# Silu on ScalarE in place of sigmoid and a product, in the output gates of a four-layer kernel

## The edit

ScalarE applies Silu to `g_out` in place. The product on VectorE (layers 0 to 2) and the one on GpSimd (layer 3) are gone; `xn` is no longer written by the gate, and in layer 3 ScalarE itself raises the semaphore that VectorE waits on.

```diff
--- before.py
+++ after.py
@@ -993,11 +993,10 @@
         def gate_scalar(act, layer):
 
             act.wait_ge(mix_ready, layer + 1)
-            act.activation(xn[:, :, :], g_out[:, :, :], ACT.Sigmoid).then_inc(mix_sigmoid, 1)
+            act.activation(g_out[:, :, :], g_out[:, :, :], ACT.Silu).then_inc(mix_sigmoid, 1)
 
         def gate_silu_vector(dve, step, layer):
             dve.wait_ge(mix_sigmoid, layer + 1)
-            step(dve.tensor_tensor(g_out[:, :, :], g_out[:, :, :], xn[:, :, :], ALU.mult))
 
         def mix_vector(dve, step, layer, s_of):
 
@@ -2255,14 +2254,7 @@
 
         def experts3_gate_scalar(act, b):
             act.wait_ge(f3_reduced, BT * b + BT)
-            act.activation(xn[:, BT * b:BT * b + BT, :], g_out[:, BT * b:BT * b + BT, :], ACT.Sigmoid).then_inc(mix_sigmoid, 1)
-
-        def experts3_gate_gpsimd(pool):
-            for b in range(BATCH):
-                tiles = slice(BT * b, BT * b + BT)
-
-                pool.wait_ge(mix_sigmoid, 3 + b + 1)
-                pool.tensor_tensor(g_out[:, tiles, :], g_out[:, tiles, :], xn[:, tiles, :], ALU.mult).then_inc(f3_silu, 1)
+            act.activation(g_out[:, BT * b:BT * b + BT, :], g_out[:, BT * b:BT * b + BT, :], ACT.Silu).then_inc(f3_silu, 1)
 
         def experts3_vector(dve, tiles):
             chosen = picks[:, 0:TILES * 8].rearrange("p (t e) -> p t e", e=8)
@@ -2384,7 +2376,6 @@
             set_stacks(pool, 1)
             project_gpsimd(pool, 1)
             attend_gpsimd(pool, 1, range(GROUPS + 3), iter(()), [0] * (GROUPS + 3))
-            experts3_gate_gpsimd(pool)
 
         @block.scalar
         def _(act):
```

## The program it belongs to

```python
x = L0_attn_X
xn = _layernorm(x, axis=-1)
s = _L0_attn_ref(xn, ...)                 # retention
g = _silu(_L0_ffn_ref(xn, ...))           # experts, silu(z) = z * sigmoid(z)
x = x + s * g
xn = _layernorm(x, axis=-1)
s = _L1_attn_ref(xn, ...)                 # softmax attention
g = _silu(_L1_ffn_ref(xn, ...))
x = x + s * g
xn = _layernorm(x, axis=-1)
s = _L2_attn_ref(xn, ...)                 # gated recurrence
g = _silu(_L2_ffn_ref(xn, ...))
x = x + s * g
xn = _layernorm(x, axis=-1)
s = _L3_attn_ref(xn, ...)                 # softmax attention
g = _silu(_L3_ffn_ref(xn, ...))
x = x + s * g
return x
```

## The kernel as it stood

| | before |
|---|---|
| time, median of 3 runs (lowest to highest) | 981.22 us (980.23 to 983.42) |
| the profiled execution: time, span | 982.23 us, 980.5 us |
| mean granted clock of TensorE, share of full speed | 0.856 |
| busy: TensorE, VectorE, ScalarE, GpSimd | 76%, 64%, 45%, 32% |
| chain that ended last: TensorE, VectorE, ScalarE, GpSimd, issue | 54%, 20%, 7%, 6%, 6% |

### One profiled run, no edit

The page is one execution under the profiler, slowest core; times in us unless marked ns, Lnnn a source line. Parts: engine busy times, 40 slices in busy tenths (PEclk is TensorE's granted clock), DMA queues, the critical chain, the costliest instruction groups (busy, mean ns, idle before and its releaser), DMA issues.

```text
span 980.5 us, 17855 instructions
## 1 busy us (share of the span) xinstructions
PE 748.6 (76%) x6120; PEld 501.4 (51%) x6121; DVE 629.0 (64%) x1090; ACT 440.3 (45%) x959; POOL 309.5 (32%) x454
## 2 busy tenths in 40 slices
PE   4769787616477998999977358886955589999984
PEld 4347544314247996555546234873744355555432
DVE  3622456696962444888854764336596978888588
ACT  3312222232125574777765151545424147777653
POOL 2422254541770102555201284147702111111011
PEclk9879999956767999999985588987675769999998
DMA  9954000001642221333150012521700842221001
GB/s 333 332 158 140 27 17 13 13 16 65 177 175 68 80 58 41 85 82 82 46 119 1 14 37 78 148 77 43 201 6 16 215 138 60 59 58 39 2 0 43
DMA packets 73459, 82.46 MB, mean 84 GB/s; under 512 B 11200, under 2 KB 57024, under 8 KB 73152
## 3 DMA queue, kind: packets, MB, share of 16 engines
q1 hardware_dynamic: 65888, 64.22, 22.7%
q0 software_dynamic: 7520, 17.58, 6.0%
HBM read 47.30 MB, written 34.08 MB: 83 GB/s over the span
## 4 chain that ended last, share of the span: by engine, by line
PE 54%; DVE 20%; ACT 7%; POOL 6%; issue 6%; DMA 4%; SPq 2%; ACTq 0%; DVEq 0%; POOLq 0%
PE banks L1412 8%; PE banks L1365 6%; POOL rows_in L816 5%; PE banks L1741 4%; PE banks L1337 4%; PE banks L1748 3%; PE banks L903 2%; PE banks L385 2%; PE banks L2253 2%; PE banks L1875 2%; PE banks L1882 2%; PE banks L1387 2%; PE banks L2051 2%; DVE arena L1941 2%; PE banks L911 1%
## 5 line engine op out<-in xcount | busy, mean ns | idle before, releaser
L1525 DVE TENSOR_REDUCE arena<-banks 128x1 f32<-128x384 f32 (+3 forms) x352 | 205.6, 637 | 46.8 <-PE banks L1345 43.9
L1621 ACT ACTIVATE arena<-banks 128x512 f32<-128x512 f32 x320 | 176.8, 598 | 86.9 <-PE banks L1387 78.0
L1337 PE MATMUL banks<-arena 56*128 56x384 bf16 (+3 forms) x512 | 133.5, 326 | 24.3 <-DMA arena<-k_rows 11.6
L1365 PE MATMUL banks<-arena 56*128 56x384 bf16 (+3 forms) x512 | 120.4, 306 | 14.5 <-DMA arena<-arena 5.9
L816 POOL DMA_INDIRECT rows_in<-xn,slots x80 | 84.4, 1056 | 82.3 <-DVE slots L768 43.1
L1342 PE MATMUL banks<-masks 64*128 64x128 bf16 (+2 forms) x352 | 91.9, 261 | 0.0
L1412 PE MATMUL banks<-arena 128*18 128x512 f32 (+3 forms) x1024 | 88.4, 440 | 0.0
L827 POOL DMA_INDIRECT arena<-rows_out,slots x80 | 80.6, 1008 | 23.4 <-issue 21.5
L1387 PE MATMUL banks<-masks 64*128 64x256 bf16 (+1 forms) x320 | 80.0, 250 | 0.0
L1365 PEld LDWEIGHTS banks<-arena 56*128 56x128 bf16 x512 | 41.8, 94 | 73.5 <-ACT arena L1621 50.7
L1345 PE MATMUL banks<-masks 64*128 64x64 bf16 (+2 forms) x352 | 74.9, 213 | 0.0
(11 more groups left out here) (292 smaller groups left out, 1655.8 us busy)
## 6 DMA issues: line engine op xcount, KB each, us to landing
arena<-q_rows SPq DMA_DIRECT2D x32, 224.0 KB
arena<-k_rows SPq DMA_DIRECT2D x32, 224.0 KB
rows_out<-arena POOLq DMA_DIRECT2D x22, 256.0 KB, 2.7
arena<-in_L_ffn_W SPq DMA_DIRECT2D x16, 256.0 KB, 3.1
rows_in<-zeros SPq DMA_DIRECT2D x1, 3072.0 KB, 18.0
q_rows<-arena SPq DMA_DIRECT2D x8, 384.0 KB, 5.9
k_rows<-arena SPq DMA_DIRECT2D x8, 384.0 KB, 5.9
arena<-rows_in SPq DMA_DIRECT2D x12, 256.0 KB, 3.1
```

The source lines that it names most:

```text
L1337: pe.matmul(banks[:, bank, g * length:(g + 1) * length], stack_q[rows_at, h, qt * P:(qt + 1) * P], stack_k[rows_at, h, 0:length], start=(g ...
L1365: pe.matmul(banks[:, bank, col:col + SEQ - kt * P], stack_k[rows_at, h, kt * P:(kt + 1) * P], stack_q[rows_at, h, kt * P:SEQ], start=start ...
L1525: dve.tensor_reduce(neg_max[:, st.t % 2, first:first + heads, qt], banks[:, bank, 0:heads * length].rearrange("p (g l) -> p g l", g=heads) ...
L1621: act.activation(to, scores, ACT.Exp).then_inc(at_exp, 1)
```

## Expected

The prediction took VectorE's in-order chain to set the end where the change acts, each join waiting for its gate. Layers 0 to 3 summed as 2.28 + 0 + 1.1 + 1.06 = 4.4 us, giving 976.8 us, range 973.5 to 980.2.

## On the chip

The edit hardly moved the run time (-0.45%).

| | before | after |
|---|---|---|
| time, median of 13 runs (lowest to highest) | 981.07 us (979.18 to 983.42) | 976.95 us (972.28 to 980.58) |
| the profiled execution: time, span | 982.23 us, 980.5 us | 978.88 us, 977.2 us |
| mean granted clock of TensorE in that execution | 0.856 | 0.854 |

The ratio after to before is 0.9955, with a 95% interval of 0.9942 to 0.9969: 3.0 to 5.7 us of 981.07, and 4.4 us at the ratio itself. The table's medians differ by 4.1 us.

A forecast was written before the change was run, and what follows sets the result against it.

The forecast's parts named there:

- Layer 0: the full product, 2.28 us: Between the group norm's last product and the first join, VectorE's product ran with no wait on either side: 2.28 us gained.
- The table load costs nothing: At layer 0's gate, even a 1.28 us load behind the sum ends before VectorE comes free: no extra load on the path.
- Silu costs what sigmoid costs: At the gate on ScalarE, Silu was assumed to cost what sigmoid does; layer 0's gate function takes 1.91 us.
- Layer 1: nothing: The join waits for TensorE anyway, after 1.38 us idle; dropping the product only lengthens that wait: 0.
- Layer 2: 1.1 us forecast, 0.96 measured: The product hides most of the first transposes; the join can begin near 734.75 in place of 735.87: about 1.1 us.
- Layer 3: 1.06 us forecast, 1.07 measured: VectorE's join beside GpSimd's last product took 1.75 us against 0.69 in layer 1; without GpSimd, 1.06 us back on the tail.
- the strongest way to slower: Shifted stages meet a lower granted clock: 0.84 for 0.856 over TensorE's 54% of the chain, costing 10 us; slower 0.07.

## Afterwards

### Why the prediction was right

**The main cause.** The change made the kernel faster by 4.4 us (ratio 0.9955, interval 0.9942 to 0.9969; medians 981.07 and 976.95 us). VectorE's product stood on the chain that sets the end in layer 0 (2.3 us) and partly in layer 2 (1.0 us), and in layer 3 GpSimd's last product held up a join of VectorE (1.07 us). With the products put back in layers 0 and 2 alone the kernel took 980.31 us, 3.4 us more; with layer 3 alone changed it took 980.45 us, 1.1 us less than the 981.54 us measured beside it. The parts, 3.4 and 1.1 us, add up to the whole within their noise of about 1 us each. The interval of the 1.1 us (ratio 0.9977 to 1.0003) reaches no change, so that part rests on its row: the join took 0.68 us in place of 1.75.

**Layer 0: the full product, 2.28 us.** Forecast from a product that ran back to back between the group norm and the first join. The time between those two fell by 2.31 us. It passed through: the executions profiled before and after were 2.90 us apart at that join, 0.6 us of it from further ahead, and still 2.86 us apart at layer 1's gate, nearly 300 us later.

**The table load costs nothing.** Forecast, because another load had run in ScalarE's idle time ahead of its function. In the changed kernel the loads of layers 0 and 2 ran at 194.43 and 712.65, while Silu itself began at 202.23 and 721.03, when its input was ready. ScalarE's busy time grew by these two loads, and neither of them is on the chain that ended last. They are new because layers 0 and 2 use sigmoid ahead of the gate, so the kernel before had its table in place there; layer 1's gate, behind an exponential, has a load in both kernels. The Trainium skill, "ScalarE activation tables: per-element evaluation and per-set limits", section "What a function is on this engine", prices the change of table set at one load of 1283 ns, and the 1283 ns of each load in the trace agree.

**Silu costs what sigmoid costs.** Assumed, and so: 1,910 ns against 1,911 ns for 2,048 columns, 630 ns against 630 ns for 512. The same section of the Trainium skill states that with the same operands the instruction costs the same whichever table is read; these durations agree.

**Layer 1: nothing.** Forecast, because VectorE's join there waited 1.38 us for TensorE with the product in place. Without it the wait was 4.04 us. With the product put back in layer 1 alone the kernel took 977.07 us, the changed kernel's time, and the wait was 1.85 us. A product of 2.28 us that fits in a wait was worth nothing.

**Layer 2: 1.1 us forecast, 0.96 measured.** The forecast was that the product hid most of the first transposes on TensorE. The step was right and its size a little high: a quarter of the sixteen transposes' 3.67 us, 0.92 us, and 0.14 us for the handover were counted up to the join's start, 1.06 us. It took 1.22 us, of which the first four transposes are 1.13 us on the chain.

**Layer 3: 1.06 us forecast, 1.07 measured.** The forecast read this from one slow instruction, 1.75 us where its like took 0.69, beside a GpSimd product. That the neighbour was the reason was an inference then. A GpSimd product put back beside it, into a tile that nobody reads, made the join 1.75 us again, though no engine waits for that product. GpSimd's product lost time there too: it started 0.11 us after a VectorE operation of 0.69 us had started, and took 1.71 us where another of its shape took 1.27 us beside a reduction. The slow join ended 0.54 us after GpSimd's product did. This looks like each waiting for the other in turn, which no run here tests by itself. The Trainium skill, "SBUF — State Buffer", section "Who interferes with whom", states that a VectorE instruction with two SBUF inputs contends with a GpSimd instruction that reads SBUF, and that a reduction does not; this case's rows agree on both. A reduction of VectorE that ran beside a GpSimd product in layer 3 before the change took 1.92 us, and the same one took 1.92 us after it, with GpSimd idle.

**The granted clock of TensorE.** The prediction named a mean of 0.84 in place of 0.856, for 10 us, as the strongest way to slower. It did not come: the profiled execution had 0.854. But the clock did move about 1 us in the two traces: eight transposes in layer 1 took 1.09 and 1.12 us in groups of four after, at a granted clock of 0.52, and 0.63 and 0.66 us before, at 0.84. A kernel whose first three layers were those of before showed 1.11 us for the second group, so this can come without the change. Another 1.0 us between the norm and the expert part of layer 3 was not traced to a row, so its cause stays open.

The clock may also have taken part in the measured difference. Its median was 0.857 over the 13 runs of the changed kernel and 0.854 over the 25 runs of before taken beside the experiments, means 0.858 and 0.854. A straight line through the runs of one kernel, before or after, gives about 4 us less for 0.01 more clock. By this estimate a little over 1 us of the measured gain may have come with the clock, whether by chance or by the change, and some 3.3 us would stand at an equal clock. The 4.3 us of the three places are read between neighbouring rows and do not hang on this. The mechanism of the forecast held; that its 976.8 us lies within 0.2 us of the median, where single runs spread over 8 us, is partly luck.

### What to carry to other kernels

Price a removed instruction by the gap between the work ahead of it and the work behind it, not by its own time: of three equal products of 2.28 us, one was worth 2.3 us, one 1.0 and one nothing, by what else its successor waited for. Look down a group for one instruction far above the others of its shape, and at what the other engines ran beside it: work on GpSimd can cost VectorE time with no semaphore between them, here 1.07 us. A table load was free where ScalarE idled ahead of the function (6.5 us in layer 0), and stood in the way where ScalarE was busy up to it, as in layer 1, where the load and the gate lie on the chain, 3.2 us in all, before and after.

### What the runs showed of the hardware

The times of one and the same kernel spread by more than the change moved them: 13 runs of the changed kernel lay between 972.28 us, at a mean granted clock of 0.865, and 980.58 us, at 0.854. Not all of it is in the mean clock: three runs at 0.854 took 977.63, 978.88 and 980.58 us. A change of 4 us in this kernel needs the rows around it, or many runs, to be told from that spread.
